# Selective state space layer on one core: one run for the four groups of y's products of each half of the heads, and another order on every engine

## The chip, the cores and the metric

One core of a Trainium2 chip runs the whole kernel. The metric is the device time in microseconds (us). Three runs of the kernel before gave 2369.4 to 2370.84 us, with a median of 2370.4 us.

## The reference

The input u has 2 sequences of 4096 tokens with 512 features. It is normalised over the features (xn). Two branches start from xn and are multiplied:

```
zxbcdt = xn @ W_in                      # z 1024, x 1024, B 128, C 128, dt 16 heads
xBC    = silu(conv4(xBC) + conv_b)      # causal, four taps, per channel
y      = ssd(x * dt, A * dt, B, C)      # per head of 64: decayed products within a chunk,
                                        # and a state 128 x 64 carried from chunk to chunk
y      = (y + x * D) * silu(z)
s      = rms_norm(y) * norm_w @ W_out
g      = silu(sigmoid(xr @ W_r) * (relu(xk @ W_k)^2 @ W_v))
out    = u + s * g
```

## The kernel before

The kernel has two stages, one after the other. The first (`ffn_phase`, 16 tiles of 512 tokens) computes the gate g, writes it and the split columns of xn to DRAM, and prepares the decays: `cum_rows` (running sums of the log decays, by row), `grow_rows` (growth from the chunk's start) and `decs`. The diff doesn't touch it. The second (`ssm_phase`) goes over 32 tiles of 256 tokens, each of two chunks of 128 (c = 0, 1), with 16 heads in two halves (h = 0, 1). A tile's four units are, by `CH`, (c, h) = (0,0), (1,0), (0,1), (1,1): units 0 and 1 are the first half of the heads, 2 and 3 the second.

Every engine has a `body(n, first_tile, last_tile)`, an order written out by hand, which runs for tile 0, in a hardware loop for tiles 1 to 30, and for tile 31. Each engine works its queue strictly in that order. Waits are written out as `wait_ge` on semaphores that count finished pieces.

TensorE, per tile: ten projections `project(n, q)` (x, B, C channels), four `z_part(n, u)`, the output products `output(n - 1, u)` of the tile before, transposes (`b_pair`, `x_pair`), `chunk_products`, `sum_squares`, and for each unit i the following. `diag(n, i)` (line 1702, matmuls at 1711) multiplies x with the decayed and masked B C products `lm`; `off(n, i)` (line 1715, matmuls at 1726) multiplies the state before the chunk with C grown by its decays, `ct_grown`; `new_state(n, i)` (matmul at 1696) makes what the chunk adds to the state. The groups of y are 8 fp32 matmuls each, which the trace shows as 16, on blocks of 64 output partitions. All three-way split products (hi/lo) are recorded at line 1628, in `product`.

GpSimd: `grow_ct(n, i)` (line 1179) multiplies the growth rows, which a DMA has put into `ct_grown[:, i % 2]`, with C. There are two such buffers for four units, so that the rows of unit 2 can be loaded only behind `off` 0, and those of unit 3 only behind `off` 1. `decay_state(n, i)` (1197) decays the state; `add_residual` (1231) ends the tile before. VectorE: taps (1436) and `conv_out` (1447) of the convolution, `by_head` (1465, 1468), `z_gate` (1472), `mask(n, i)` (1490), `add_y` (1496), `y_low` (1502), `finish` (1511), `add_state(n, i)` (1518). ScalarE: `conv_in`, `conv_tanh`, `decay(n, u)` (relu and exp on the decay rows of unit u // 2), `round_x` (1274, rounds the loaded x and its low part for the next tile), `z_tanh`, `y_high`, squares.

SyncE issues the DMAs of the second stage on one queue: `load_cum(n, i)` (1105: decay rows of unit i, waits for `diag` i of the tile before), `load_grow(n, i)` (1111), `load_x(n)` (1085, 1086), `load_dec`, `load_columns`, `store_out` (1116) and `load_rest` (1123, 1124: gate and residual of the tile). The waits of the two groups of y before the change are:

```python
def diag(n, i, first_tile):      # waits: lm_done n*4+i+1, xdd_done, o_mult if i == 0
def off(n, i, first_tile):       # waits: ct_done n*4+i+1, state_set
```

## Time and profile before

| | us |
|---|---|
| median of three runs | 2370.4 |
| the profiled execution | 2370.25 |
| its span, first to last instruction | 2368.5 |
| TensorE busy | 2303.3 (97%) |
| VectorE, ScalarE, GpSimd busy | 1832.0, 1439.4, 1144.1 |

The profile is one execution. A matmul row with a count merges consecutive matmuls; the ends of matmuls are modelled, so that the time of a group is best read from its start to the start of the next one. A bracket at the end of a row tells how long the engine was idle ahead of it, and what released it. "to landing" is the time from the issue of a DMA to the signal of its arrival. The mean granted clock of TensorE over the span is 0.992 of full speed.

### The profile page before, as it was taken

The numbers are of one execution on the slowest core, as the hardware profiler recorded it, in microseconds if no ns is written. First come the engines' busy times: TensorE is split into PE (matmuls) and PEld (weight loads), VectorE is DVE, ScalarE is ACT, GpSimd is POOL, SyncE is SP. The second block draws the span as 40 slices with busy tenths as digits, with TensorE's granted clock in tenths as the row PEclk, the third lists the DMA queues.
The fourth block names the chain that finished last, engine by engine and source line by source line (L and its number), as shares of the span: only waits on it lengthen the run. The fifth ranks groups of instructions, "written<-read, shape, count | busy, mean of one in ns | idle before, by whom it ended". The sixth has DMA issues, their size and how long they took to land.

```text
span 2368.5 us, 51242 instructions
## 1 busy us (share of the span) xinstructions
PE 2303.3 (97%) x16720; PEld 1982.5 (84%) x16720; DVE 1832.0 (77%) x3361; ACT 1439.4 (61%) x3239; POOL 1144.1 (48%) x932
## 2 busy tenths in 40 slices
PE   6999999999959999999999999999999999999998
PEld 5777777777748888889888888888888888888897
DVE  6877878787857787777777778778777777777876
ACT  4555555656556665666666666666566666666663
POOL 3434343333303555555555555555555555555555
PEclk9999999999989999999999999999999999999999
DMA  6332323232333334443334444333444433344431
GB/s 207 114 109 97 126 92 130 92 130 92 113 129 109 117 126 154 150 145 125 117 117 139 156 138 150 117 117 117 155 156 136 134 117 117 129 160 141 152 117 54
DMA packets 158636, 301.48 MB, mean 127 GB/s; under 512 B 26512, under 2 KB 65424, under 8 KB 158096
## 3 DMA queue, kind: packets, MB, share of 16 engines
q1 hardware_dynamic: 158608, 301.13, 37.9%
q8 instruction: 15, 0.25, 0.0%
q14 instruction: 13, 0.11, 0.0%
HBM read 230.80 MB, written 70.29 MB: 127 GB/s over the span
## 4 chain that ended last, share of the span: by engine, by line
PE 66%; DMA 2%; ACT 1%; DVE 1%; issue 0%; POOL 0%; SPq 0%; POOLq 0%; ACTq 0%; DVEq 0%
PE s_proj L1628 26%; PE s_out L1628 15%; PE s_state_ps L1696 4%; PE s_state_ps L1628 4%; PE s_g_ps L1628 4%; PE s_pair L1711 3%; PE s_pair L1684 3%; PE s_out L1711 2%; PE s_pair L1726 2%; DMA ahead_w_in_raw<-cum_rows 2%; PE s_out L1726 2%; ACT ahead_w_in_raw L1306 1%; PE s_g_ps L1670 1%; PE s_pair L1736 0%; DMA s_gz<-in_L_attn_W_out 0%
## 5 line engine op out<-in xcount | busy, mean ns | idle before, releaser
L1628 PE MATMUL s_proj<-ahead_x_split,ahead_front 128*128 128x260 f32 (+1 forms) x5376 | 717.4, 288 | 26.4 <-DVE ahead_w_in_raw L1436 20.8
L1628 PEld LDWEIGHTS s_proj<-ahead_x_split,ahead_front 128*128 128x128 f32 x5376 | 672.5, 190 | 47.9 <-DVE ahead_w_in_raw L1436 21.3
L1436 DVE SCALAR_TENSOR_TENSOR ahead_w_in_raw<-s_proj,ahead_taps,ahead_w_in_raw 128x256 f32<-128x256 f32 x960 | 456.3, 481 | 175.7 <-ACT ahead_w_in_raw L1282 156.3
L1179 POOL TENSOR_TENSOR s_ct_grown<-s_ct_grown,s_ct 128x1024 f32<-128x1024 f32 x128 | 305.2, 2395 | 140.3 <-DMA s_ct_grown<-grow_rows 119.1
L1306 ACT ACTIVATE ahead_w_in_raw<-ahead_w_in_raw,s_cum 128x128 f32<-128x128 f32 x1024 | 325.2, 389 | 55.7 <-DMA ahead_w_in_raw<-cum_rows 55.3
L1282 ACT ACTIVATE ahead_w_in_raw<-s_proj,ahead_tap_bias,ahead_taps 128x256 f32<-128x256 f32 x320 | 179.8, 562 | 280.2 <-DVE s_xs L1447 146.8
L1628 PE MATMUL s_out<-s_wo_hi,s_y_hi 128*128 128x512 f32 x512 | 203.7, 398 | 1.4 <-DVE s_y_lo L1502 1.4
L1628 PE MATMUL s_out<-s_wo_hi,s_y_lo 128*128 128x512 f32 x512 | 203.1, 397 | 0.0
L1628 PE MATMUL s_out<-s_wo_lo,s_y_hi 128*128 128x512 f32 x512 | 202.4, 395 | 0.0
L1205 POOL TENSOR_TENSOR s_gz<-s_xs,s_gz 128x512 f32<-128x512 f32 x128 | 165.2, 1302 | 64.5 <-DVE s_xs L1496 64.5
L786 PE MATMUL f_ps_k<-ahead_front 128*128 128x512 f32 x768 | 182.9, 394 | 6.1 <-DVE ahead_front L606 6.1
L1294 ACT ACTIVATE s_xs<-ahead_w_in_raw 128x256 f32<-128x256 f32 x320 | 128.9, 413 | 95.2 <-DVE ahead_w_in_raw L1436 94.4
L786 PE MATMUL f_ps_r<-ahead_front 128*128 128x512 f32 x768 | 181.5, 392 | 0.0
L1197 POOL TENSOR_TENSOR s_state<-ahead_w_in_raw,s_dec 128x512 f32<-128x512 f32 x64 | 66.9, 1046 | 230.5 <-PE s_out L1726 230.5
L786 PEld LDWEIGHTS f_ps_k<-ahead_front 128*128 128x128 f32 x768 | 145.0, 190 | 39.7 <-issue 6.3
L1490 DVE TENSOR_TENSOR ahead_w_in_raw<-ahead_w_in_raw,s_gm 128x1024 f32<-128x1024 f32 x128 | 170.8, 1335 | 0.0
L411 ACT ACTIVATE ahead_front<-ahead_x_raw 128x512 fp32r<-128x512 f32 x128 | 80.9, 632 | 144.9 <-DVE ahead_x_raw L615 144.8
L786 PEld LDWEIGHTS f_ps_r<-ahead_front 128*128 128x128 f32 x768 | 142.9, 188 | 29.6
L1310 ACT ACTIVATE ahead_w_in_raw<-ahead_w_in_raw 128x512 f32<-128x512 f32 x256 | 162.0, 633 | 8.1
L338 POOL TENSOR_TENSOR f_dt<-f_xt 128x512 f32<-128x512 f32 x64 | 78.8, 1261 | 170.9 <-ACT f_xt L402 170.9
L1447 DVE SCALAR_TENSOR_TENSOR s_xs<-s_xs,ahead_w_in_raw 128x256 f32<-128x256 f32 x256 | 117.2, 469 | 36.5 <-ACT s_xs L1294 36.5
L1210 POOL TENSOR_TENSOR ahead_w_in_raw<-ahead_w_in_raw 128x512 f32<-128x512 f32 x64 | 83.3, 1301 | 116.9 <-ACT ahead_w_in_raw L1323 116.9
(185 smaller groups left out, 4604.1 us busy)
## 6 DMA issues: line engine op xcount, KB each, us to landing
ahead_w_in_raw<-cum_rows SPq DMA_DIRECT2D x128, 512.0 KB, 5.3
s_ct_grown<-grow_rows SPq DMA_DIRECT2D x128, 512.0 KB, 5.9
ahead_x_raw<-xh_cols SPq DMA_DIRECT2D x32, 520.0 KB, 4.2
ahead_x_raw<-xl_cols SPq DMA_DIRECT2D x32, 520.0 KB, 5.2
xh_cols<-ahead_front SPq DMA_DIRECT2D x16, 1024.0 KB, 4.5
xl_cols<-ahead_x_split SPq DMA_DIRECT2D x16, 1024.0 KB, 7.0
s_gate<-gate_rows SPq DMA_DIRECT2D x32, 512.0 KB, 7.3
s_residual<-in_L_attn_u SPq DMA_DIRECT2D x32, 512.0 KB, 8.4
```

The lines of the kernel that those rows point to most:

```text
L786: last = nc.tensor.matmul(out, a(k), b(k), start=(k == 0 and j == 0), stop=(k == KD - 1 and j == 2))
L1179: nc.gpsimd.tensor_tensor(v, v, ct[:, c * P:(c + 1) * P].unsqueeze(1).to_broadcast([P, HALF, P]), ALU.mult)\
L1205: nc.gpsimd.tensor_tensor(gz[:, u, :], xs[:, 2 * u:2 * u + 2, :].rearrange("p b t -> p (b t)"), gz[:, u, :], ALU.mult).then_inc(S["y_done" ...
L1282: nc.scalar.activation(acc[:, q % 2, :], proj_ps[q % 2][:, HALO:W], ACT.Identity, bias=tap_bias[:, j:j + 1], scale=taps[:, j, N_TAP - 1:N_ ...
L1294: nc.scalar.activation(xs[:, max(q - 2, q % 2), :], acc[:, q % 2, :], ACT.Tanh).then_inc(S["tanh_done"], 1)
L1306: nc.scalar.activation(lm[:, i, g, :], lm[:, i, g, :], ACT.Relu, bias=cum[:, c, at:at + 1], scale=-1.0).then_inc(S["relu_done"], 1)
L1310: nc.scalar.activation(v, v, ACT.Exp, scale=-1.0).then_inc(S["exp_done"], 1)
L1436: nc.vector.scalar_tensor_tensor(acc[:, q % 2, :], proj_ps[q % 2][:, t + 1:t + 1 + T], taps[:, j, t:t + 1], acc[:, q % 2, :], ALU.mult, AL ...
L1447: nc.vector.scalar_tensor_tensor(out, x, 1.0, acc[:, q % 2, :], ALU.add, ALU.mult)\
L1490: nc.vector.tensor_tensor(v, v, gm[:, c:c + 1, :].to_broadcast([P, HALF, P]), ALU.mult)\
L1628: last = nc.tensor.matmul(out, a(k), b(k), start=(k == 0 and j == 0), stop=(k == blocks - 1 and j == 2))
L1711: last = nc.tensor.matmul(y_block(j, e, c), xd[:, c, at:at + HEAD], lm[:, i, 2 * (j - 4 * h) + e, :], start=(c == 0 and j % 2 == 0), stop= ...
```

## The change

`diag` and `off` lose their waits. A new function `units(n, h)` has them in front: for both units of the half, the masks, the x tiles and both grown C tiles, and in tiles after the first one the state of the tile before; then it runs `diag`, `off`, `diag`, `off`, with one wait for the state between the chunks ahead of the last. `new_state(n, 0)` runs ahead of the first run instead of behind the first `diag`, and `new_state(n, 3)` stands at the head of the next tile's body. `output` 1 and 2, `z_part` 0 and 1 and the transposes take other places. SyncE issues `load_x(n + 1)` between the growth rows of unit 2 and the decay rows of unit 1, and the store and the loads of gate and residual at the end. GpSimd runs `decay_state` 2 behind `grow_ct` 3. The orders of VectorE and ScalarE change as well; for VectorE the middle of the diff is shown. Of ScalarE, `z_tanh` 0 moves behind `decay` 5, `decay(n + 1, 1)` ahead of `z_tanh` 2, `decay(n + 1, 3)` behind `y_high` 1. The end of VectorE's body is now `z_gate` 2, `add_y` 3, `add_state` 2, `z_gate` 3, `y_low` 0, `y_low` 1, `add_y` 4, `add_y` 5.

```diff
@@ -1139,23 +1139,24 @@
                 load_cum(0, i, True)
 
             def body(n, first_tile, last_tile):
-                if not first_tile:
-                    store_out(n - 1)
                 if not last_tile:
                     load_columns(n + 1)
-                    load_x(n + 1)
                     load_cum(n + 1, 0)
                 load_grow(n, 2)
                 if not last_tile:
+                    load_x(n + 1)
                     load_cum(n + 1, 1)
                 load_grow(n, 3)
-                load_rest(n, first_tile)
+                if not last_tile:
+                    load_dec(n + 1)
+                    load_cum(n + 1, 2)
+                    load_cum(n + 1, 3)
+                    load_grow(n + 1, 0)
+                if not first_tile:
+                    store_out(n - 1)
                 if not last_tile:
                     load_grow(n + 1, 1)
-                    load_cum(n + 1, 3)
-                    load_dec(n + 1)
-                    load_cum(n + 1, 2)
-                    load_grow(n + 1, 0)
+                load_rest(n, first_tile)
 
             steps(sp_, body)
             for c in range(C):
@@ -1236,20 +1237,21 @@
                     gate_y(n - 1, 2)
                     sum_half(n - 1, 0)
                     gate_y(n - 1, 3)
-                decay_state(n, 0, first_tile)
-                if not first_tile:
                     sum_half(n - 1, 1)
                     sum_all(n - 1)
+                decay_state(n, 0, first_tile)
+                if not first_tile:
                     rms_factor(n - 1)
                 grow_ct(n, 0)
+                if not first_tile:
+                    add_residual(n - 1, 0)
                 grow_ct(n, 1)
-                if not first_tile:
-                    add_residual(n - 1, 0)
+                decay_state(n, 1, first_tile)
+                if not first_tile:
                     add_residual(n - 1, 1)
-                decay_state(n, 1, first_tile)
-                decay_state(n, 2, first_tile)
                 grow_ct(n, 2)
                 grow_ct(n, 3)
+                decay_state(n, 2, first_tile)
                 gate_y(n, 0)
                 gate_y(n, 1)
                 decay_state(n, 3, first_tile)
...
+                mask_g(n, first_tile)
+                conv_tap(n, 6, 0)
+                conv_tap(n, 6, 1)
                 by_head(n, 0, first_tile)
-                conv_tap(n, 6, 0)
-                mask_g(n, first_tile)
-                conv_tap(n, 6, 1)
-                z_gate(n, 0)
                 conv_tap(n, 6, 2)
                 conv_tap(n, 7, 0)
+                mask(n, 0)
                 conv_tap(n, 7, 1)
+                conv_out(n, 6, first_tile)
                 if not first_tile:
                     finish(n - 1, 0)
-                mask(n, 0)
+                by_head(n, 1, first_tile)
+                z_gate(n, 0)
                 if not first_tile:
                     finish(n - 1, 1)
                 conv_tap(n, 7, 2)
-                by_head(n, 1, first_tile)
+                conv_tap(n, 8, 0)
+                conv_tap(n, 8, 1)
                 mask(n, 1)
-                conv_out(n, 6, first_tile)
+                conv_tap(n, 8, 2)
                 mask(n, 2)
+                conv_out(n, 7, first_tile)
                 add_state(n, 0)
-                conv_tap(n, 8, 0)
-                conv_out(n, 7, first_tile)
-                conv_tap(n, 8, 1)
-                conv_tap(n, 8, 2)
+                conv_out(n, 8, first_tile)
                 conv_tap(n, 9, 0)
                 conv_tap(n, 9, 1)
                 conv_tap(n, 9, 2)
...
@@ -1699,12 +1698,8 @@
             def y_block(j, e, c):
                 return y_pair(j)[e * HEAD:(e + 1) * HEAD, c * P:(c + 1) * P]
 
-            def diag(n, i, first_tile):
+            def diag(n, i):
                 c, h = CH[i]
-                pe.wait_ge(S["lm_done"], n * 4 + i + 1)
-                pe.wait_ge(S["xdd_done"], n * QT + 2 * (h + 1))
-                if i == 0 and not first_tile:
-                    pe.wait_ge(S["o_mult"], C * n)
                 for j in range(4 * h, 4 * h + 4):
                     for e in range(2):
                         at = j * P + e * HEAD
@@ -1712,13 +1707,8 @@
                                                 start=(c == 0 and j % 2 == 0), stop=False)
                 last.then_inc(S["diag_done"], 1)
 
-            def off(n, i, first_tile):
+            def off(n, i):
                 c, h = CH[i]
-                pe.wait_ge(S["ct_done"], n * 4 + i + 1)
-                if c:
-                    pe.wait_ge(S["state_set"], n * 4 + i)
-                elif not first_tile:
-                    pe.wait_ge(S["state_set"], 4 * n - 2 + i)
                 before = state_in(i)
                 for j in range(4):
                     for e in range(2):
@@ -1728,6 +1718,21 @@
                                                 stop=(c == 1 and j % 2 == 1))
                     if j % 2:
                         last.then_inc(S["off_done"], 1)
+
+            def units(n, h, first_tile):
+                i = 2 * h
+                pe.wait_ge(S["xdd_done"], n * QT + i + 2)
+                pe.wait_ge(S["lm_done"], n * 4 + i + 2)
+                pe.wait_ge(S["ct_done"], n * 4 + i + 2)
+                if not first_tile:
+                    if h == 0:
+                        pe.wait_ge(S["o_mult"], C * n)
+                    pe.wait_ge(S["state_set"], 4 * n - 2 + i)
+                diag(n, i)
+                off(n, i)
+                diag(n, i + 1)
+                pe.wait_ge(S["state_set"], n * 4 + i + 1)
+                off(n, i + 1)
 
             def sum_squares(n):
                 pe.wait_ge(S["sq_sum"], 4 * (n + 1))
@@ -1752,58 +1757,54 @@
                     last.then_inc(S["part_done"], 1)
 
             def body(n, first_tile, last_tile):
+                if not first_tile:
+                    new_state(n - 1, 3)
                 project(n, 0, first_tile)
                 project(n, 1, first_tile)
                 if not first_tile:
                     output(n - 1, 0)
                 project(n, 2, first_tile)
                 project(n, 3, first_tile)
+                if not first_tile:
+                    output(n - 1, 1)
+                project(n, 4, first_tile)
+                project(n, 5, first_tile)
+                if not first_tile:
+                    output(n - 1, 2)
+                b_pair(n, first_tile)
+                if not first_tile:
+                    sum_squares(n - 1)
+                chunk_products(n)
+                project(n, 6, first_tile)
+                project(n, 7, first_tile)
+                x_pair(n, 0, first_tile)
+                x_pair(n, 1, first_tile)
                 z_part(n, 0, first_tile)
-                project(n, 4, first_tile)
-                if not first_tile:
-                    output(n - 1, 1)
-                project(n, 5, first_tile)
-                x_pair(n, 0, first_tile)
-                b_pair(n, first_tile)
-                if not first_tile:
-                    sum_squares(n - 1)
-                project(n, 6, first_tile)
-                if not first_tile:
-                    output(n - 1, 2)
-                chunk_products(n)
-                x_pair(n, 1, first_tile)
-                project(n, 7, first_tile)
                 if not first_tile:
                     output(n - 1, 3)
+                project(n, 8, first_tile)
                 z_part(n, 1, first_tile)
-                project(n, 8, first_tile)
                 project(n, 9, first_tile)
-                diag(n, 0, first_tile)
                 new_state(n, 0)
-                diag(n, 1, first_tile)
-                off(n, 0, first_tile)
-                off(n, 1, first_tile)
+                units(n, 0, first_tile)
+                z_part(n, 2, first_tile)
                 x_pair(n, 2, first_tile)
-                z_part(n, 2, first_tile)
+                x_pair(n, 3, first_tile)
                 new_state(n, 1)
-                x_pair(n, 3, first_tile)
                 z_part(n, 3, first_tile)
                 new_state(n, 2)
-                diag(n, 2, first_tile)
-                off(n, 2, first_tile)
-                diag(n, 3, first_tile)
-                off(n, 3, first_tile)
-                new_state(n, 3)
+                units(n, 1, first_tile)
 
             pe.wait_ge(S["w_lo_set"], KD)
             body(0, True, False)
             with pe.Fori(1, N - 1) as n:
                 body(n, False, False)
             body(N - 1, False, True)
+            new_state(N - 1, 3)
             output(N - 1, 0)
             output(N - 1, 1)
+            output(N - 1, 2)
             sum_squares(N - 1)
-            output(N - 1, 2)
             output(N - 1, 3)
 
 
```

## Rows read from the trace of the kernel before

**Rows 1.** The page: busy time by engine, and the shares of the last chain.
```profile
PE 2303.3 (97%) x16720; PEld 1982.5 (84%) x16720; DVE 1832.0 (77%) x3361; ACT 1439.4 (61%) x3239; POOL 1144.1 (48%) x932
...
PE 66%; DMA 2%; ACT 1%; DVE 1%; issue 0%; POOL 0%; SPq 0%; POOLq 0%; ACTq 0%; DVEq 0%
```
**Rows 2.** Timeline of TensorE, one tile: start, length, engine, line, operation, operands, count.
```profile
1471.54 3.44 PE L1628 MATMUL s_proj<-ahead_x_split,ahead_front 128*128 128x260 f32 x24
...
1502.32 3.03 PE L1628 MATMUL s_proj<-ahead_x_split,ahead_front 128*128 128x260 f32 x24
1505.28 1.09 PE L1711 MATMUL s_out<-ahead_w_in_raw 128*64 128x128 f32 x16
1506.31 1.13 PE L1696 MATMUL s_state_ps<-ahead_w_in_raw,s_b_tok 128*128 128x512 f32 x2
1507.36 1.09 PE L1711 MATMUL s_out<-ahead_w_in_raw 128*64 128x128 f32 x16
1508.29 1.04 PE L1726 MATMUL s_out<-s_ct_grown,s_state 128*64 128x128 f32 x16
1509.16 1.04 PE L1726 MATMUL s_out<-s_ct_grown,ahead_w_in_raw 128*64 128x128 f32 x16
1510.14 0.66 PE L1684 MATMUL s_pair<-ident,s_xs 128*128 128x128 f32 x4
...
1517.81 1.02 PE L1696 MATMUL s_state_ps<-ahead_w_in_raw,s_b_tok 128*128 128x512 f32 x2
1518.76 1.09 PE L1711 MATMUL s_pair<-ahead_w_in_raw 128*64 128x128 f32 x16
...
1521.43 1.04 PE L1726 MATMUL s_pair<-s_ct_grown,ahead_w_in_raw 128*64 128x128 f32 x16
...
1522.97 3.44 PE L1628 MATMUL s_proj<-ahead_x_split,ahead_front 128*128 128x260 f32 x24
```
**Rows 3.** Timeline of SyncE's DMA issues in the same tile.
```profile
1504.61 0.39 SPq L1085 DMA_DIRECT2D ahead_x_raw<-xh_cols  x1
...
1506.57 0.35 SPq L1105 DMA_DIRECT2D ahead_w_in_raw<-cum_rows  x1
1509.53 0.34 SPq L1111 DMA_DIRECT2D s_ct_grown<-grow_rows  x1
1510.14 0.33 SPq L1105 DMA_DIRECT2D ahead_w_in_raw<-cum_rows  x1
1510.74 0.33 SPq L1111 DMA_DIRECT2D s_ct_grown<-grow_rows  x1
1511.33 0.38 SPq L1123 DMA_DIRECT2D s_gate<-gate_rows  x1
```
**Rows 4.** Timeline of GpSimd, same tile: the two `grow_ct` of the second half.
```profile
1514.97 2.42 POOL L1179 TENSOR_TENSOR s_ct_grown<-s_ct_grown,s_ct 128x1024 f32<-128x1024 f32 x1 [3.30 <-DMA s_ct_grown<-grow_rows]
1518.08 2.39 POOL L1179 TENSOR_TENSOR s_ct_grown<-s_ct_grown,s_ct 128x1024 f32<-128x1024 f32 x1 [0.68 <-DMA s_ct_grown<-grow_rows]
```
**Rows 5.** VectorE: `finish` in the same tile's timeline, and the page's group of masks.
```profile
1498.42 0.74 DVE L1511 SCALAR_TENSOR_TENSOR s_gate<-s_out,s_rms,s_gate 128x512 f32<-128x512 f32 x1
...
L1490 DVE TENSOR_TENSOR ahead_w_in_raw<-ahead_w_in_raw,s_gm 128x1024 f32<-128x1024 f32 x128 | 170.8, 1335 | 0.0
```
**Rows 6.** Tile 0: first x load, release of `grow_ct` 3; landing of growth rows 1, 0.
```profile
729.65 0.38 SPq L1085 DMA_DIRECT2D ahead_x_raw<-xh_cols  x1
...
742.13 2.38 POOL L1179 TENSOR_TENSOR s_ct_grown<-s_ct_grown,s_ct 128x1024 f32<-128x1024 f32 x1 [0.68 <-DMA s_ct_grown<-grow_rows]
...
DMA to landing us min/median/max: 4.2/5.2/6.1
```
**Rows 7.** Tile 0: TensorE's idle; stretches (busy PE to POOL, PEclk, DMA share, GB/s).
```profile
741.79 0.83 PE L1684 MATMUL s_pair<-ident,s_xs 128*128 128x128 f32 x4 [3.55 <-DVE s_xs L1447]
...
742.00:744.00 2.00, 2.00 (x12) 2.00 (x11) 2.00 (x4) 1.75 (x5) 1.87 (x1) 0.53 0.49 188
744.00:746.00 2.00, 2.00 (x13) 2.00 (x13) 2.00 (x5) 0.00 (x0) 0.51 (x1) 0.61 0.01 3
```

More of the change, by code:

```diff
@@ L1141, in body @@
             def body(n, first_tile, last_tile):
+                if not last_tile:
+                    load_columns(n + 1)
+                    load_cum(n + 1, 0)
+                load_grow(n, 2)
+                if not last_tile:
+                    load_x(n + 1)
+                    load_cum(n + 1, 1)
+                load_grow(n, 3)
+                if not last_tile:
+                    load_dec(n + 1)
+                    load_cum(n + 1, 2)
+                    load_cum(n + 1, 3)
+                    load_grow(n + 1, 0)
                 if not first_tile:
@@ L1144, in body @@
                 if not last_tile:
[L1145 to L1158 removed]
+                    load_grow(n + 1, 1)
+                load_rest(n, first_tile)
             steps(sp_, body)
@@ L1238, in body @@
                     gate_y(n - 1, 3)
+                    sum_half(n - 1, 1)
+                    sum_all(n - 1)
                 decay_state(n, 0, first_tile)
                 if not first_tile:
-                    sum_half(n - 1, 1)
-                    sum_all(n - 1)
                     rms_factor(n - 1)
                 grow_ct(n, 0)
-                grow_ct(n, 1)
                 if not first_tile:
                     add_residual(n - 1, 0)
+                grow_ct(n, 1)
+                decay_state(n, 1, first_tile)
+                if not first_tile:
                     add_residual(n - 1, 1)
-                decay_state(n, 1, first_tile)
-                decay_state(n, 2, first_tile)
                 grow_ct(n, 2)
                 grow_ct(n, 3)
+                decay_state(n, 2, first_tile)
                 gate_y(n, 0)
@@ L1521, in body @@
                 if not first_tile:
-                    add_y(n - 1, 5)
                     add_y(n - 1, 6)
-                    z_gate(n - 1, 3)
-                    y_low(n - 1, 0)
-                    y_low(n - 1, 1)
                 conv_tap(n, 0, 0)
@@ L1532, in body @@
                 conv_tap(n, 1, 2)
+                conv_out(n, 0, first_tile)
                 if not first_tile:
-                    add_state(n - 1, 3)
-                conv_out(n, 0, first_tile)
+                    y_low(n - 1, 2)
                 conv_out(n, 1, first_tile)
+                conv_tap(n, 2, 0)
                 if not first_tile:
                     add_y(n - 1, 7)
-                conv_tap(n, 2, 0)
                 conv_tap(n, 2, 1)
@@ L1545, in body @@
                 conv_tap(n, 3, 2)
+                if not first_tile:
+                    add_state(n - 1, 3)
                 conv_tap(n, 4, 0)
@@ L1584, in body @@
                 conv_tap(n, 9, 2)
+                add_y(n, 0)
+                z_gate(n, 1)
+                conv_out(n, 9, first_tile)
                 mask(n, 3)
-                conv_out(n, 8, first_tile)
-                conv_out(n, 9, first_tile)
+                add_y(n, 1)
+                add_y(n, 2)
                 by_head(n, 2, first_tile)
@@ L1590, in body @@
                 add_state(n, 1)
-                add_y(n, 0)
-                z_gate(n, 1)
-                add_y(n, 1)
-                add_y(n, 2)
+                z_gate(n, 2)
+                add_y(n, 3)
                 add_state(n, 2)
-                add_y(n, 3)
-                z_gate(n, 2)
+                z_gate(n, 3)
+                y_low(n, 0)
+                y_low(n, 1)
                 add_y(n, 4)
+                add_y(n, 5)
             dve.wait_ge(ahead.params_loaded, 16 * ahead.N_SMALL)
@@ L1608, in _ @@
             steps(dve, body)
-            add_y(N - 1, 5)
             add_y(N - 1, 6)
-            z_gate(N - 1, 3)
-            y_low(N - 1, 0)
-            y_low(N - 1, 1)
+            y_low(N - 1, 2)
+            add_y(N - 1, 7)
             add_state(N - 1, 3)
-            add_y(N - 1, 7)
-            y_low(N - 1, 2)
             y_low(N - 1, 3)
```

47 lines of the change are left out of this document (19 added, 28 removed).

## The prediction

> **What bounds the kernel now.** I read the page first: the busy line and the chain that ended last [rows 1]. TensorE is busy 97% of the span, VectorE 77%, and the chain runs over TensorE for 66% of the span and over DMA for only 2%. So the second stage is a dense stream of products, and a change helps only by making that stream shorter and hurts as soon as it leaves a hole in it. Then I read one tile of the second stage in the timeline of TensorE [rows 2]. I take tile time 0 at the first projection, 1471.54; the next tile's begins at 1522.97, so a step takes 51.43 us, and no row between shows idle time. All times below written as t are us from that zero. At t = 30.78 (1502.32) the last two projections start, at 33.74 `diag` 0, at 38.60 the stream leaves the first four groups, at 47.22 `diag` 2 starts. Third, the issue times of SyncE and GpSimd's two `grow_ct` calls of the second half [rows 3, 4], since these feed what the change puts in front.
>
> **The part that saves: fewer changes between groups.** In the trace `diag` 0 lasts until the state product 1.03 us later, that product holds the stream for 1.05, and the next groups take 0.93, 0.87 and 0.98 [rows 2]. Together with the two projections (2.96) that is 7.82 us. The changed order is projections, state product, `diag`, `off`, `diag`, `off`. A state product that stands behind projections and ahead of `diag` is there already, at 1517.81: 0.95 us. A `diag` behind it takes 0.93 at most, each group within the run 0.87 (1508.29 to 1509.16), the last 0.98, and the two projections 2.84, since the 0.12 of their wait on the `diag` behind them is gone. The sum is 2.84 + 0.95 + 0.93 + 0.87 + 0.87 + 0.98 = 7.44, a gain of 0.38. From 1510.14 to 1518.76 (two turns of x, two z products, two state products) there are 8.62 us; the same pieces in another order have one change between kinds fewer, about 0.1, so 8.5. All products ahead of t = 30.78 are the same in number and kind, and I cost their new order at nothing. If nothing waits, a step takes 51.43 - 0.45 = 50.98 us, between 51.3 (only half of it comes) and 50.7.
>
> So in the new step, without waits: state product 0 at t = 33.62, `diag` 0 at 34.57, `off` 0 at 35.50, `diag` 1 at 36.37, `off` 1 from 37.24 to 38.22, and `diag` 2 wants to start at 38.22 + 8.5 = 46.7.
>
> **The waits in front of the first half.** They ask for masks 0 and 1, `grow_ct` 0 and 1 and the last `finish`, by t = 34.57. `finish` of the first half tile runs at t = 26.88 today [rows 5], right behind its half of the output product, and output product 3 keeps its place. Behind it VectorE has, ahead of mask 1: `by_head` 1, `z_gate` 0, `finish` 1 and three taps, 3.9 us by the durations of the neighbouring rows, then the mask (1.34 [rows 5]): done by about t = 32.9. GpSimd adds the residual of one half and then has `grow_ct` 1 of 2.4 us: by about t = 32. Both leave more than 1.5 us. The state product ahead needs `z_gate` 0, which is done earlier. I cost these waits at 0; the cover is those 1.5 us, and whatever comes later than that is paid in full.
>
> **The waits in front of the second half.** This is the part that decides. Before, `diag` 2 asks only for its mask; `off` 3, 2.67 us later at 1521.43, is the first that needs `grow_ct` 3. That call starts when its rows land, at 1518.08, and ends at 1520.47: 0.96 us of reserve [rows 2, 4]. Now `units` waits for both grown halves before `diag` 2, so three groups that covered the transfer are queued behind the wait, and with them `off` 3, state product 3 and the next tile. Who can't be hurried is SyncE's transfer into the buffer that `off` 1 has only just left.
>
> The issues in the new order: the row load of decays 0 follows `diag` 0 by 0.26 (1506.57 against 1506.31) [rows 2, 3], at t = 35.76. The growth rows 2 follow `off` 0 by 0.37, at 36.74. Then come the two x loads, which before went out 1.96 us ahead of all this (1504.61). At 0.6 per issue (1510.14 to 1510.74) they are at 37.3 and 37.9, decays 1 at 38.5 and growth rows 3 at 39.1. Thus five blocks of about 0.5 MB stand ahead of the one that TensorE will wait for, all issued within 3.4 us. What leaves is the gate and residual load behind it (1511.33), now at the end of the body.
>
> Landing time, from both sides. Low end: growth rows 3 land 7.3 us after their issue today (1510.74 to 1518.08), with less ahead of them; that gives t = 46.4. The other end: in tile 0 exactly these six blocks were issued in one run, x first: from 729.65 to the landing that releases GpSimd at 742.13 are 12.48 us [rows 6]. From 35.76 that is t = 48.2. One block alone takes 4.2 us, and the last of the other batch 6.1 [rows 6], which shows how much of it is queueing. I take 47.8: near the row with the same six blocks, a little less because there 1 MB of gate and residual were in the queue as well. `grow_ct` 3 then takes 2.39 [rows 4] and ends at 50.2; `grow_ct` 2 in front of it is through long before. TensorE goes on at about 50.3 instead of 46.7: a hole of 3.6 us in every tile that loads the next one. VectorE's part of the same wait is done by about t = 45. Behind the wait, `off` 3 also needs add_state 2, which needs `decay_state` 2 behind `grow_ct` 3: 1.04 + 0.68 after it, inside the 2.67 us of the three groups. It costs nothing more.
>
> **The sum.** 31 tiles (0 to 30) load x and decays for the next and pay 3.6 - 0.45 = 3.15 us: 97.7. The last tile has no such loads and gains its 0.45. Against the profiled execution, 2370.25 us (span 2368.5), this gives 2467 us. The median of the runs shown is 2370.4, the same. Tile 0 has no output products to fill the stream; its new order can cost up to 4 us or nothing, left in the range. The low end of the landing gives a hole of 2.2 and 2424 us, the high one 4.0 and 2480 us.
>
> **Everything else that moves.** store_out goes out some us later and gate and residual land in the next tile at about t = 14, half a step ahead of `finish`: covered. x lands by about t = 45; `round_x` can't start before the last z product, near t = 46, and is done before the late start of the next tile, thanks to the hole; if the hole were gone, its 2.2 us would have about 2 us of reserve. `y_low` 0 and 1 now stand ahead of the first taps and wait for `gate_y` 0 and 1, behind `grow_ct` 3 on GpSimd: taps 0 should end near t = 5 of the next tile, against 6.1, where projection 2 needs them. VectorE and ScalarE have the same instructions as before and idle 23% and 39% of the span [rows 1]. State product 3 stands ahead of the loop's body instead of behind it: same neighbours.
>
> **Rivals.**
> Rival B, the clock falls too. In tile 0 TensorE stood idle for 3.55 us ahead of 741.79; right after it the granted clock was 0.53 and 0.61 of full speed over two stretches of 2 us, i.e. 3.44 us at 1.2 GHz instead of 2.4, 1.72 us of work lost [rows 7]. The hole that I forecast is of that length, just about. If it falls in each tile, 31 x 1.72 = 53 us come on top: 2520. Against it: the one row is at the edge, and a hole of 3 us has no row. The Trainium skill, TensorE: Matmul & The Clock Gate, section "HAM oscillation — how this bites in real kernels", tells of a kernel whose every wait for a transfer dropped the clock, so that each burst began cold. By that rule the time would be this rival's.
> Rival C, the queue is quicker: landing 7.3 us after the issue as today, 2424 us, clock untouched. For it: with gate and residual gone from behind, no engine shares its time. By the rule of the Trainium skill, DMA: Bandwidth & Descriptors, section "Anatomy of one DMA — SWDGE (gpsimd) path" (2.0 us and bytes over 436 GB/s, stated for GpSimd's queue), six blocks would take an estimated 9.2 us, land at t = 45.0 and give some 2380 us. The 4.2 us of one block here, where that rule gives 3.2, speak against it.
> Rival D, the other side: the transfer lands within 5.1 us of its issue, at t = 44.2, and `grow_ct` 3 ends at 46.6. No hole is left and 32 x 0.45 = 14 us are gained: 2356. It decides from a landing ahead of t = 44.6, where the hole is 0.45; five blocks in the queue and the 7.3 us of today speak against it. That the grouping saves nothing is no case of its own: it changes the sum by 14 us.
> Rival E, another wait in front binds as well, the tap and mask chain of VectorE ahead of the first half: 1 us late is 31 us more, 2498.
>
> **Chances.** Forecast 0.50, B 0.24, C 0.13, D with its neighbourhood of no change 0.07, E 0.06. The range 2415 to 2525 takes in C, E and most of B. Faster by over 0.2% 0.05, within 0.2% (about what a measurement of this kernel can tell) 0.03, slower 0.92.
>
> **What would show it.** In the profile after, TensorE's weight loads of `diag` 2 idle some 3.6 us, released by GpSimd's `grow_ct`; SyncE's growth rows 3 take 8 to 9 us to land; the stretch from the state product 0 to the end of `off` 1 takes about 4.6 us; the granted clock stays at 1.00 in the step, or not (B). Step of 54.6 us. It is wrong if the rows land in 5 us, or if a long idle stands elsewhere, ahead of the first half or of a projection.

## The result and the profile after

The changed kernel takes 2535.28 us (median of 4 runs, 2530.72 to 2539.85), the kernel before 2370.08 in the same comparison: ratio 1.0697, 95% interval 1.0677 to 1.0717. That is 165 us slower. The forecast was 2467 us, 97 us slower; its range ended at 2525. The profiled execution took 2530.72 us, with a span of 2529.0 and a mean granted clock of 0.963.

First the page of the kernel after, its busy line, the shares of the last chain, the group that now waits, and two rows of its DMA issues (KB each, us to landing). They answer to [rows 1] and to the blocks of [rows 3].

```profile
PE 2348.1 (93%) x16720; PEld 2044.5 (81%) x16720; DVE 1824.1 (72%) x3361; ACT 1447.0 (57%) x3239; POOL 1122.6 (44%) x932
...
PE 54%; DMA 7%; POOL 6%; issue 5%; ACT 1%; DVE 0%; SPq 0%; POOLq 0%; ACTq 0%; DVEq 0%
...
L1706 PE MATMUL s_pair<-ahead_w_in_raw 128*64 128x128 f32 x1024 | 106.6, 373 | 121.7 <-POOL s_ct_grown L1180 121.7
...
ahead_w_in_raw<-cum_rows SPq DMA_DIRECT2D x128, 512.0 KB, 6.4
s_ct_grown<-grow_rows SPq DMA_DIRECT2D x128, 512.0 KB, 8.1
```

TensorE's share falls from 97% to 93%. The chain now has 7% of DMA, 6% of GpSimd and 5% of "issue" in it, where before no engine but TensorE had more than 2%. `diag` of the second half stood idle for 121.7 us, and one of its matmuls takes 373 ns on the mean, where the same matmul takes 276 ns on the mean of the kernel before. These are two losses, a wait and a slower run behind it.

The timeline of TensorE, one tile of the kernel after, answers to [rows 2]:

```profile
1492.15 3.42 PE L1627 MATMUL s_proj<-ahead_x_split,ahead_front 128*128 128x260 f32 x24
...
1525.77 1.02 PE L1695 MATMUL s_state_ps<-ahead_w_in_raw,s_b_tok 128*128 128x512 f32 x2
1526.72 1.09 PE L1706 MATMUL s_out<-ahead_w_in_raw 128*64 128x128 f32 x16
...
1529.39 1.04 PE L1716 MATMUL s_out<-s_ct_grown,ahead_w_in_raw 128*64 128x128 f32 x16
1530.36 3.11 PE L1627 MATMUL s_proj<-ahead_x_split,ahead_front 128*128 128x256 f32 x24
...
1537.88 1.02 PE L1695 MATMUL s_state_ps<-ahead_w_in_raw,s_b_tok 128*128 128x512 f32 x2
1543.32 1.97 PE L1706 MATMUL s_pair<-ahead_w_in_raw 128*64 128x128 f32 x16 [4.42 <-POOL s_ct_grown L1180]
```

The tile starts at 1492.15, so the state product ahead is at t = 33.62 and the stream leaves the first four groups at t = 38.21. The forecast had 33.62 and 38.22. The whole run of five takes 4.59 us, as forecast, and no wait stands in front of it. State product 2 starts at t = 45.73; `diag` 2 could follow 0.95 us later, at 46.68, and starts at 51.17: a hole of 4.49 us here. SyncE's issues and GpSimd's calls show why, and answer to [rows 3] and [rows 4]:

```profile
1528.01 0.34 SPq L1105 DMA_DIRECT2D ahead_w_in_raw<-cum_rows  x1
1528.89 0.33 SPq L1111 DMA_DIRECT2D s_ct_grown<-grow_rows  x1
1529.61 0.38 SPq L1085 DMA_DIRECT2D ahead_x_raw<-xh_cols  x1
1530.08 0.46 SPq L1086 DMA_DIRECT2D ahead_x_raw<-xl_cols  x1
1530.80 0.74 SPq L1105 DMA_DIRECT2D ahead_w_in_raw<-cum_rows  x1
1531.82 0.84 SPq L1111 DMA_DIRECT2D s_ct_grown<-grow_rows  x1
```

```profile
1535.22 2.42 POOL L1180 TENSOR_TENSOR s_ct_grown<-s_ct_grown,s_ct 128x1024 f32<-128x1024 f32 x1 [4.08 <-DMA s_ct_grown<-grow_rows]
1540.71 2.35 POOL L1180 TENSOR_TENSOR s_ct_grown<-s_ct_grown,s_ct 128x1024 f32<-128x1024 f32 x1 [3.08 <-DMA s_ct_grown<-grow_rows]
1543.02 1.04 POOL L1198 TENSOR_TENSOR ahead_w_in_raw<-s_state,s_dec 128x512 f32<-128x512 f32 x1
```

Growth rows 3 are issued at 1531.82 (t = 39.67) behind five blocks that went out from t = 35.86 on, and release GpSimd at 1540.71: 8.9 us from issue to use, where before it was 7.3. The row at 1543.02 is `decay_state` 2, which begins when `grow_ct` 3 is done, and `diag` 2 starts 0.3 us after that. Over the tiles the waits are these (us in total, times, longest):

```profile
PE s_pair L1706 <- POOL s_ct_grown L1180: 121.7, 31, 4.8
```

121.7 us of idle TensorE in 31 tiles. Read from the starts, the gap between state product 2 and `diag` 2 is 4.94 us on the mean of these 31, less the 0.95 of before: a hole of 3.99 us. Last, the windows behind the hole (busy PE, PEld, DVE, ACT, POOL, then PEclk, DMA share and GB/s), which answer to [rows 7]:

```profile
1540.00:1542.00 2.00, 0.00 (x0) 0.00 (x0) 0.00 (x0) 1.97 (x6) 1.28 (x1) 0.82 0.01 2
1542.00:1544.00 2.00, 0.69 (x7) 0.71 (x9) 0.00 (x0) 1.48 (x3) 2.00 (x2) 0.50 0.00 0
1544.00:1546.00 2.00, 2.00 (x23) 2.00 (x21) 0.69 (x1) 0.60 (x2) 2.00 (x3) 0.50 0.00 0
1546.00:1548.00 2.00, 2.00 (x22) 2.00 (x20) 1.45 (x3) 1.88 (x6) 1.36 (x2) 0.50 0.00 0
1548.00:1550.00 2.00, 2.00 (x27) 1.59 (x23) 2.00 (x4) 1.07 (x3) 0.74 (x1) 0.97 0.04 10
```

The granted clock falls to 0.50 of full speed, 1.2 GHz instead of 2.4, some 2 us before the hole ends, and stays there for 6.8 us, 4.8 of them under work. The run from `diag` 2 to state product 3, 3.64 us before, takes 5.96 in this tile, and 5.59 on the mean of the 31 (4.94 to 6.57; one tile alone, with an idle of 3.32 us, ran it in 3.64). So the clock costs 1.95 us a tile on the mean of all 31. A dense step is t = 46.68 + 3.64 + 0.56 = 50.88 us, 0.55 less than before. Together: 31 x (3.99 + 1.95 - 0.55) - 0.55 = 166.5 us. The medians differ by 165. The two profiled executions, from which these terms are read, differ by 160.5 (2530.72 against 2370.25), so 6 us are left over. Tile 0 accounts for 5 of them. In the kernel before it holds the 3.55 us of idle and the low clock of [rows 7]; the kernel after has no wait at that place. The work behind the last tile is 2 us shorter as well.

### The profile page after: what moved, and what is told of

It reads as the page before. It is cut to its first block, busy times and chain, and to the rows that moved or that the text cites. A ratio compares the mean times of both kernels' runs of the same rounds, so it can differ in the third digit from the quotient of the medians.

```text
span 2529.0 us, 50964 instructions
## 1 busy us (share of the span) xinstructions
PE 2348.1 (93%) x16720; PEld 2044.5 (81%) x16720; DVE 1824.1 (72%) x3361; ACT 1447.0 (57%) x3239; POOL 1122.6 (44%) x932
## 4 chain that ended last, share of the span: by engine, by line
PE 54%; DMA 7%; POOL 6%; issue 5%; ACT 1%; DVE 0%; SPq 0%; POOLq 0%; ACTq 0%; DVEq 0%
PE s_proj L1627 18%; PE s_out L1627 14%; DMA s_ct_grown<-grow_rows 7%; POOL s_ct_grown L1180 6%; PE s_pair L1706 4%; PE s_state_ps L1627 4%; PE s_g_ps L1627 4%; PE s_pair L1716 3%; PE s_state_ps L1695 2%; PE s_out L1706 1%; PE s_out L1716 1%; PE s_pair L1683 1%; PE s_g_ps L1669 1%; PE s_pair L1741 0%; DMA s_gz<-in_L_attn_W_out 0%
## 5 line engine op out<-in xcount | busy, mean ns | idle before, releaser
L1439 DVE SCALAR_TENSOR_TENSOR ahead_w_in_raw<-s_proj,ahead_taps,ahead_w_in_raw 128x256 f32<-128x256 f32 x960 | 448.5, 481 | 177.0 <-ACT ahead_w_in_raw L1284 162.1
L1706 PE MATMUL s_pair<-ahead_w_in_raw 128*64 128x128 f32 x1024 | 106.6, 373 | 121.7 <-POOL s_ct_grown L1180 121.7
L1706 PEld LDWEIGHTS s_pair<-ahead_w_in_raw 128*64 128x64 f32 x1024 | 91.5, 197 | 147.2 <-issue 147.2
L1521 DVE TENSOR_TENSOR ahead_w_in_raw<-ahead_w_in_raw,s_state_ps 128x512 f32<-128x512 f32 x64 | 44.0, 688 | 187.6 <-POOL ahead_w_in_raw L1198 175.4
L1198 POOL TENSOR_TENSOR s_state<-ahead_w_in_raw,s_dec 128x512 f32<-128x512 f32 x64 | 73.4, 1146 | 198.6 <-PE s_out L1716 186.5
L1232 POOL TENSOR_TENSOR s_gate<-s_gate,s_residual 128x512 f32<-128x512 f32 x64 | 82.5, 1288 | 175.0 <-DVE s_gate L1514 175.0
```

The source lines that it names most:

```text
L1232: nc.gpsimd.tensor_tensor(gate[:, c, :], gate[:, c, :], residual[:, c, :], ALU.add)\
L1439: nc.vector.scalar_tensor_tensor(acc[:, q % 2, :], proj_ps[q % 2][:, t + 1:t + 1 + T], taps[:, j, t:t + 1], acc[:, q % 2, :], ALU.mult, AL ...
L1706: last = nc.tensor.matmul(y_block(j, e, c), xd[:, c, at:at + HEAD], lm[:, i, 2 * (j - 4 * h) + e, :], start=(c == 0 and j % 2 == 0), stop= ...
```

## The experiments

The kernel before ran beside all of them on the same chips, with medians of 2369.3 to 2370.8 us.

**Where the x loads stand.** The changed kernel with `load_x` back in its old place.

```diff
                 if not last_tile:
                     load_columns(n + 1)
+                    load_x(n + 1)
                     load_cum(n + 1, 0)
                 load_grow(n, 2)
                 if not last_tile:
-                    load_x(n + 1)
                     load_cum(n + 1, 1)
                 load_grow(n, 3)
```

> The changed kernel with one thing put back: SyncE issues the two x loads ahead of the decay rows of unit 0, as before, not between growth rows 2 and decay rows 1. Theory (the hole ahead of diag 2 is the landing of growth rows 3 behind five blocks): the rows then land some 7.3 us after their issue instead of 8.9, the hole shrinks from 4.0 to about 1.9 us, the clock no longer falls, and with the 0.65 us per tile that the denser stream saves the time is 2370 + 31 x 1.25 = 2409 us (2395 to 2425). Rival (what counts is the wait in front of the second half alone, not what stands in the queue): the hole stays near 4 us and the time near 2535 us.

Measured: 2411.04 us, ratio 1.0182 (1.0135 to 1.0229). TensorE's waits in its profile:

```profile
PE s_pair L1706 <- POOL s_ct_grown L1180: 53.3, 31, 2.6
```

The hole shrinks from 3.99 to 1.79 us on the mean of 31 tiles, read from the starts in the same way. The clock was expected to stay at full speed; it still fell in 6 of the 31. The order of the queue alone is worth 124 us, clock included, and the wait in front of the second half keeps the rest of the loss.

**Growth rows 3 first.** The same, with the rows that TensorE waits for ahead of everything else.

```diff
                 load_grow(n, 2)
+                load_grow(n, 3)
                 if not last_tile:
-                    load_x(n + 1)
                     load_cum(n + 1, 1)
-                load_grow(n, 3)
+                    load_x(n + 1)
```

> The changed kernel with growth rows 3 issued right behind growth rows 2, then decay rows 1 and the two x loads last. Theory: only two blocks stand ahead of the rows that TensorE waits for; they land by 5.5 to 6 us, GpSimd's two calls of 2.4 us in a row become the limit, the hole is 0.3 us, and x lands just in time for its rounding. 2370 + 31 x (0.3 - 0.65) = 2359 us (2350 to 2375), faster than before with all waits still in front. Rival (the front waits themselves cost, about 2 us of cover that is gone): not under 2400 us.

Measured: 2368.44 us, ratio 0.9996 (0.9987 to 1.0006). One order on SyncE takes back all of the 165 us, and the granted clock is back with it (0.992 in the profiled execution). Some hole is left:

```profile
PE s_pair L1706 <- POOL s_ct_grown L1180: 17.9, 23, 1.4
```

The front waits stay in this kernel, and still cost something in 23 tiles. 2368 is inside the range, though above the 2359 forecast: the gap ahead of `diag` 2 is 1.56 us on the mean of 32 tiles, a hole of 0.6 instead of 0.3.

**The clock.** Filler products in the hole, which compute nothing that is used.

```diff
                 pe.wait_ge(S["xdd_done"], n * QT + i + 2)
+                if h == 1:
+                    for r in range(24):
+                        nc.tensor.matmul(pair_ps[0][:, 0:256], w_hi[:, r % 4, 0:P], w_hi[:, r % 4, 256:512],
+                                         start=True, stop=True)
                 pe.wait_ge(S["lm_done"], n * 4 + i + 2)
```

> The changed kernel with 24 products of 128 x 256 on constant weights ahead of the second half's waits for masks and growth, into a tile that diag 2 starts anew: 2.8 us of extra work that lies in the hole of 4.0 us. It computes nothing that is used. Theory (the run behind the hole takes 5.6 us instead of 3.64 because the granted clock falls to half): the idle time is then near 1.2 us, the clock stays, the run takes 3.64 us again, and 31 x 1.95 = 60 us are saved less 3 us in the last tile: 2478 us (2465 to 2495), with 24 x 32 products more. Rival (the run is slow for another reason, such as GpSimd's and VectorE's accesses beside it): 2535 us or a little above.

Measured: 2470.67 us, ratio 1.0430 (1.0412 to 1.0447), with a mean clock of 0.992 as before. 768 products more, and 65 us less. The first and the last piece of the run behind the hole, in its timeline of TensorE:

```profile
1513.47 1.09 PE L1706 MATMUL s_pair<-ahead_w_in_raw 128*64 128x128 f32 x16 [0.98 <-issue]
...
1517.11 1.13 PE L1695 MATMUL s_state_ps<-ahead_w_in_raw,s_b_tok 128*128 128x512 f32 x2
```

From 1513.47 to 1517.11 are 3.64 us, what the run took before. The second loss is the clock, shown by taking it away: the accesses of GpSimd and VectorE beside the run, the other explanation, are still there. What was expected was 2478. Of the 7 us below that, 5 are the gain of tile 0, which the sum left out.

**Split waits.** The second half's growth waits in front of their own `off`, as before the change.

```diff
                 pe.wait_ge(S["lm_done"], n * 4 + i + 2)
-                pe.wait_ge(S["ct_done"], n * 4 + i + 2)
+                if h == 0:
+                    pe.wait_ge(S["ct_done"], n * 4 + i + 2)
...
                 diag(n, i)
+                if h == 1:
+                    pe.wait_ge(S["ct_done"], n * 4 + i + 1)
                 off(n, i)
                 diag(n, i + 1)
+                if h == 1:
+                    pe.wait_ge(S["ct_done"], n * 4 + i + 2)
                 pe.wait_ge(S["state_set"], n * 4 + i + 1)
                 off(n, i + 1)
```

> The changed kernel, but the second half's waits for the grown C tiles stand where they did before, each in front of its own off; all orders are the changed ones. Simple theory (the front waits are the loss, and splitting them gives the three groups back as cover): off 3 would wait only 1.3 us, 2370 + 31 x (1.3 - 0.65) = 2390 us. My theory adds that decay_state 2 is now behind grow_ct 3 on GpSimd, and off 3 needs the state that follows from it: 1.04 + 0.69 us and the signals between, about 2 us after grow_ct 3. So the hole moves to off 3 and is 3.2 us, off 3 comes only 0.8 us earlier than in the changed kernel: 2511 us if the clock still falls, down to 2450 if it stays.

Measured: 2486.23 us, ratio 1.0511 (1.0470 to 1.0552). The cover comes back and is of little use: the hole moves behind three groups, and its releaser is no longer GpSimd but VectorE's add of the state (L1521). `diag` 3 and `off` 3 in its timeline, then the row of its waits:

```profile
1514.59 1.04 PE L1706 MATMUL s_pair<-ahead_w_in_raw 128*64 128x128 f32 x16
1518.92 1.09 PE L1716 MATMUL s_pair<-s_ct_grown,ahead_w_in_raw 128*64 128x128 f32 x16 [3.29 <-DVE ahead_w_in_raw L1521]
```

```profile
PE s_pair L1716 <- DVE ahead_w_in_raw L1521: 93.4, 31, 3.6
```

The state chain behind `grow_ct` 3 (`decay_state` 2, `add_state` 2) is now what `off` 3 waits for. The simple theory, 2390, falls; mine is right about the place, and the time lies between its two ends, 2450 and 2511, as the clock falls here too (a mean of 0.976).

**Split waits and `decay_state` 2 ahead.** On GpSimd, beside the edit above:

```diff
                 decay_state(n, 1, first_tile)
+                decay_state(n, 2, first_tile)
                 if not first_tile:
                     add_residual(n - 1, 1)
                 grow_ct(n, 2)
                 grow_ct(n, 3)
-                decay_state(n, 2, first_tile)
```

> The kernel with split waits (growth waits of the second half each in front of its own off) and, beside that, decay_state 2 back ahead of grow_ct 2 and 3 on GpSimd; x still in front of growth rows 3. Theory: off 3 then waits for grow_ct 3 alone, 4.84 us after state product 2 where it wants to start at 3.62, a hole of 1.3 us, and the clock stays: 2370 + 31 x (1.3 - 0.65) = 2390 us (2380 to 2405). If the moved decay_state were not what held off 3 in the run with split waits alone, this run stays near 2486 us.

Measured: 2389.24 us, ratio 1.0076 (1.0061 to 1.0090), as forecast. The releaser is `grow_ct` again, with a third of the idle time, in its waits:

```profile
PE s_pair L1716 <- POOL s_ct_grown L1180: 30.3, 29, 1.8
```

So the move of one 1.04 us call on GpSimd is worth 97 us here once the waits are split, clock included, while in the changed kernel itself `off` 3 follows `diag` 3 without a wait.

**All three mended.** Split waits, `decay_state` 2 ahead, growth rows 3 first.

> All three mended in the changed kernel: growth rows 3 right behind growth rows 2, split waits, decay_state 2 ahead of grow_ct 2. Theory: no wait of TensorE is left in a tile, and what the denser stream saves comes out whole: 2370 - 32 x 0.65 = 2349 us (2345 to 2356), faster than both kernels. Rival (another wait takes its place, x or decay rows 1 landing late for the rounding ahead of the next tile): 2360 us or more.

Measured: 2363.14 us, ratio 0.9962 (0.9950 to 0.9975). That is 0.4% faster than the kernel before, and 14 us over the forecast, outside its range: the rival is right here. Two small waits took the place of the large one, 0.27 and 0.29 us a tile on the mean. State product 2 starts right behind VectorE's `add_state` 1, in the timelines of VectorE and TensorE:

```profile
1514.64 0.67 DVE L1521 TENSOR_TENSOR s_state<-s_state,s_state_ps 128x512 f32<-128x512 f32 x1
```

```profile
1515.46 1.10 PE L1695 MATMUL s_state_ps<-ahead_w_in_raw,s_b_tok 128*128 128x512 f32 x2
...
1520.13 1.12 PE L1695 MATMUL s_state_ps<-ahead_w_in_raw,s_b_tok 128*128 128x512 f32 x2
1521.08 1.11 PE L1627 MATMUL s_proj<-ahead_x_split,ahead_front 128*128 128x260 f32 x7
```

and from state product 3 to the next projection it takes 0.95 us, where 0.56 is the rule, since the rounding of x began late, behind its load, in ScalarE's timeline:

```profile
1518.73 2.21 ACT L1276 ACTIVATE ahead_x_split<-ahead_x_raw 128x520 fp32r<-128x520 f32 x4 [1.01 <-DMA ahead_x_raw<-xl_cols]
```

**With x ahead of everything instead.** Split waits, `decay_state` 2 ahead, x in its old place.

> The changed kernel with split waits and decay_state 2 ahead, as in the run with both, and with the x loads ahead of the decay rows of unit 0 as in the kernel before. Theory: grow_ct 3 then ends 2.7 us after state product 2 starts (mean of the run with x first), off 3 wants it at 3.6, x is long there for its rounding: no wait of TensorE is left, a tile takes 50.75 us, 2370 - 32 x 0.65 = 2349 us (2345 to 2356). Rival (state product 2 or the next projection still waits as in the run with growth rows first, 0.4 us a tile): 2362 us.

Measured: 2355.51 us, ratio 0.9941 (0.9927 to 0.9955), at the upper end of its range. The second small wait is gone. State product 2 is still 0.2 us late, as in the run above. Only the three kernels with `decay_state` 2 ahead have this. In them VectorE's mask 3 takes 2.31 us (median), and in the changed kernel 1.22. First the row of this run, then that of the changed kernel:

```profile
1504.12 2.31 DVE L1493 TENSOR_TENSOR ahead_w_in_raw<-ahead_w_in_raw,s_gm 128x1024 f32<-128x1024 f32 x1
```

```profile
1531.38 1.22 DVE L1493 TENSOR_TENSOR ahead_w_in_raw<-ahead_w_in_raw,s_gm 128x1024 f32<-128x1024 f32 x1
```

GpSimd works beside the first and not beside the second. In this run VectorE has no idle time from that mask to `add_state` 1. That GpSimd's work is what stretches the mask is not shown. No run tests it, and in the run with grouping and swap below, GpSimd works beside mask 3 for 1.1 us and it takes 1.22.

**The front waits by themselves, in the kernel before.**

```diff
+                pe.wait_ge(S["lm_done"], n * 4 + 4)
+                pe.wait_ge(S["ct_done"], n * 4 + 4)
                 diag(n, 2, first_tile)
                 off(n, 2, first_tile)
```

> The kernel before with one thing: TensorE waits for masks 3 and grow_ct 3 ahead of diag 2 instead of ahead of diag 3 and off 3. SyncE's order stays. Theory: grow_ct 3 ends at 1520.47 where diag 2 wants to start at 1518.76, a hole of 1.8 us per tile with no gain against it: 2370 + 31 x 1.8 = 2426 us (2415 to 2440; up to 1.7 us per tile more where the clock falls). With the run that puts the x loads back first, the two halves of the loss are then priced apart. Rival (front waits cost nothing while the queue is as before): 2370 us.

Measured: 2427.73 us, ratio 1.0243 (1.0228 to 1.0258), forecast 2426. From its waits of TensorE:

```profile
PE s_pair L1711 <- POOL s_ct_grown L1179: 51.0, 29, 2.2
```

51.0 us in 29 tiles are 1.76 each, and the clock fell in one of them. Two instructions on TensorE that carry no work cost 57 us, with every other queue as it was.

**The grouping by itself, in the kernel before.**

```diff
-                diag(n, 0, first_tile)
                 new_state(n, 0)
-                diag(n, 1, first_tile)
+                pe.wait_ge(S["lm_done"], n * 4 + 2)
+                pe.wait_ge(S["ct_done"], n * 4 + 2)
+                diag(n, 0, first_tile)
                 off(n, 0, first_tile)
+                diag(n, 1, first_tile)
                 off(n, 1, first_tile)
```

> The kernel before with one thing: state product 0 ahead of the first half's four groups, which run as one with their waits for masks and growth in front; all other orders stay. It measures what the grouping itself saves. By the rows of before 0.38 us a tile: 2370 - 32 x 0.38 = 2358 us (2352 to 2364). Rival (the waits in front of the first half bind): over 2370 us.

Measured: 2381.01 us, ratio 1.0050 (1.0032 to 1.0069), and uneven, 2372.66 to 2396.95. The forecast of 2358 was wrong. The trace is of the quickest execution, so it shows why nothing was gained, and not what the others lost beyond that. In its timeline of TensorE the stretch of 7.82 us is down to 7.46, as worked out, but `x_pair` 3 comes 1.11 us behind state product 1, which takes 0.86 without a wait:

```profile
1504.44 3.03 PE L1628 MATMUL s_proj<-ahead_x_split,ahead_front 128*128 128x260 f32 x24
...
1511.90 0.66 PE L1684 MATMUL s_pair<-ident,s_xs 128*128 128x128 f32 x4
...
1515.24 1.02 PE L1696 MATMUL s_state_ps<-ahead_w_in_raw,s_b_tok 128*128 128x512 f32 x2
1516.35 0.66 PE L1684 MATMUL s_pair<-ident,s_xs 128*128 128x128 f32 x4
```

Its waits of TensorE have this over the whole stage, where the kernel before has the second row:

```profile
PE s_pair L1684 <- DVE s_xs L1447: 15.6, 26, 3.8
```

```profile
PE s_pair L1684 <- DVE s_xs L1447: 4.7, 5, 3.6
```

`x_pair` 3 waits for VectorE's last `conv_out`, which waits for ScalarE's `conv_tanh` 9, which is queued behind ScalarE's wait for the decay rows of unit 0. That wait and `conv_tanh` 9 (1515.43) in the same kernel; in the last fence, the same wait in the kernel before:

```profile
1513.58 1.28 ACT L1306 ACTIVATE ahead_w_in_raw<-ahead_w_in_raw,s_cum 128x128 f32<-128x128 f32 x4 [2.43 <-DMA ahead_w_in_raw<-cum_rows]
...
1515.43 0.40 ACT L1294 ACTIVATE s_xs<-ahead_w_in_raw 128x256 f32<-128x256 f32 x1
```

```profile
1511.70 1.28 ACT L1306 ACTIVATE ahead_w_in_raw<-ahead_w_in_raw,s_cum 128x128 f32<-128x128 f32 x4 [1.45 <-DMA ahead_w_in_raw<-cum_rows]
```

The rows of unit 0 are issued behind `diag` 0, and so 0.85 us later than before, counted from the start of the last two projections (5.10 against 4.25 on the mean of 30 tiles). But they land no later (9.27 against 9.28). The chain behind them was already at its limit in the kernel before: `x_pair` 3 starts at 12.15 there and at 12.19 here, though state product 1 comes 0.36 us earlier. The waits in front of the first half don't bind; a queue behind another wait does. Two runs test that.

```diff
                 conv_tanh(n, 8, first_tile)
+                conv_tanh(n, 9, first_tile)
                 if not last_tile:
                     decay(n + 1, 0)
-                conv_tanh(n, 9, first_tile)
```

> The kernel before with the first half's groups as one run behind state product 0, and on ScalarE conv_tanh 9 ahead of decay 0 of the next tile. Theory on why the grouping alone gained nothing: the decay rows of unit 0 are issued behind diag 0, which now runs 0.75 us later; ScalarE waits for them with conv_tanh 9 queued behind, and through it VectorE's last conv_out and x_pair 3 on TensorE. With conv_tanh 9 ahead of that wait the saving comes out: 2370 - 32 x 0.4 = 2357 us (2352 to 2363). Rival (something else holds the run back): 2370 us or more.

> The kernel before with conv_tanh 9 ahead of decay 0 of the next tile on ScalarE and nothing else: the control of the run above. Theory: x_pair 3 waits up to 0.1 us a tile for this chain in the kernel before, so 2367 to 2371 us, no change that counts. If the reorder alone gave 2357 us, the grouping would have no part in it.

Measured: grouping and swap 2349.17 us, ratio 0.9913 (0.9898 to 0.9928); swap alone 2361.58 us, ratio 0.9965 (0.9951 to 0.9978). Both are below their ranges (2352 to 2363, and 2367 to 2371), since the swap alone is worth more than I thought: the chain cost the kernel before 0.2 us a tile (steps of 51.22 instead of 51.41 on the mean), and 2.6 us in tile 0, whose idle of 3.55 us [rows 7] is gone. The difference of the two runs, 12.4 us, is the grouping: 0.39 us a tile by the medians and 0.36 by the steps of the two traces (51.22 and 50.86), where the forecast had 0.38. `x_pair` 3 now follows state product 1 directly, in the timeline of TensorE with both edits:

```profile
1501.24 1.02 PE L1696 MATMUL s_state_ps<-ahead_w_in_raw,s_b_tok 128*128 128x512 f32 x2
1502.10 0.60 PE L1684 MATMUL s_pair<-ident,s_xs 128*128 128x128 f32 x4
```

2349 us is the fastest kernel of this study, 0.9% ahead of the one before.

## Why the prediction was wrong, point by point

- **The dense stream.** Right. The gain of the first half was put at 0.38 us a tile and measured as 0.36 to 0.39 in isolation; the new step without waits at 50.98, and it is 50.88.
- **Waits in front of the first half: 0.** Right in the changed kernel, whose stream leaves that half at the forecast time to 0.01 us. That it also needs `conv_tanh` 9 ahead of `decay` 0, which the change brings, I had not seen; without it the grouping alone gains nothing.
- **Where the time is lost.** Right: the hole ahead of `diag` 2, released by `grow_ct` 3, with five blocks ahead of growth rows 3. Putting the rows first takes all of the loss back, the front waits alone cost 57 us, and the state chain behind `grow_ct` 3 is covered in the changed kernel, as said.
- **Its size.** A little short. The landing was put at t = 47.8, between 46.4 and 48.2. It was at 48.56 in the traced tile and at 48.1 on the mean of the 31; the hole on the mean was 3.99 instead of 3.6. This term is 12 us of the 68 missing. From the first of the six issues to `grow_ct` 3 I had 12.04 us, and the mean is 12.22 (11.25 to 13.05). The rest is a first issue 0.1 us later and 0.26 us instead of 0.1 from `grow_ct` 3 to `diag` 2. So 12.48 us in tile 0, where SyncE also paused for 2.5 us among the six, was a little high for the mean, as I had taken it; my reason, the megabyte of gate and residual behind it, no run tests. (The row "4.2/5.2/6.1" of [rows 6] is of the growth rows issued at 1522.5 and 1525.2, behind the tile of [rows 2]; in tile 0 they took 3.9 and 6.7.)
- **Tile 0.** Put at "up to 4 us or nothing" of loss and left in the range. It gained 5 us instead, for its idle of 3.55 us and the low clock behind it went away with `conv_tanh` 9 ahead of `decay` 0. By luck this hides a part of the miss.
- **The step that failed: the clock stays at full speed.** I gave the falling clock (rival B) 0.24 and 1.72 us a tile, and left it out of the sum, since the one row stood "at the edge". It fell in 30 of 31 tiles and cost 2.01 us in each, 60 us in all; the filler run gives 65 back. The rest of the miss was there: with the hole of 3.99, this term and the step of 50.88 the sum is 2537. A forecast hole as long as the one row that shows the fall is evidence for the fall, not a coin's edge, and the hole's own upper end (4.0) was beyond that row. The Trainium skill, TensorE: Matmul & The Clock Gate, section "HAM oscillation — how this bites in real kernels", tells that a wait in every pass makes every burst begin cold. The trace agrees for 30 of its 31 bursts.
- **The range.** It ended at 2525, with rival B at 2520, because B's 53 us were put on the likeliest hole and not on the long one. Both bad ends together, 4.0 and 1.72, would have been 2533.

## What to carry to other kernels

Before waits are put in front of a group, add up from the trace when each awaited thing is ready and which instructions had covered it until then; the wait costs that cover, whatever the group saves. A load that someone waits for goes ahead of loads that nobody waits for yet: the last of the six half-megabyte blocks here came 12.2 us after the first issue, where the first one of a batch took 4.2. If a forecast has TensorE idle for as long as some row in which its clock fell, put the clock into the sum.

## What the runs showed of the hardware

TensorE's clock can fall behind a hole shorter than the 3.55 us of [rows 7]. In the run with the x loads first 25 tiles had idle times of 0.6 to 2.4 us and kept their clock, yet in 6, such as this one with 1.95 us idle, the clock went down after TensorE had been at work again for about 1.3 us (timeline of TensorE, then windows with the columns of those above):

```profile
2227.06 1.09 PE L1706 MATMUL s_pair<-ahead_w_in_raw 128*64 128x128 f32 x16 [1.95 <-POOL s_ct_grown L1180]
2227.95 1.59 PE L1716 MATMUL s_pair<-s_ct_grown,s_state 128*64 128x128 f32 x16
2229.27 1.98 PE L1706 MATMUL s_pair<-ahead_w_in_raw 128*64 128x128 f32 x16
```

```profile
2226.00:2228.00 2.00, 0.94 (x18) 0.97 (x20) 0.09 (x1) 1.24 (x3) 2.00 (x3) 1.00 0.00 0
2228.00:2230.00 2.00, 2.00 (x28) 2.00 (x25) 0.60 (x1) 0.85 (x2) 2.00 (x2) 0.59 0.00 0
2230.00:2232.00 2.00, 2.00 (x24) 2.00 (x22) 1.71 (x3) 1.88 (x6) 1.27 (x2) 0.56 0.00 0
```

Tiles of the same run with idle times of 2.41 and 2.43 us went both ways, so the length of one hole does not decide it alone; what does was not tried further. And a DMA's issue can take longer where several are under way: SyncE was busy 0.74 and 0.84 us with the fifth and the sixth block above (medians of the 31 tiles 0.46 and 0.60), against 0.33 to 0.35 for these loads in [rows 3].
